# Expert results added to the output rows by accumulating transfers, with GpSimd's small work moved and a third result bank, in a two-layer transformer kernel

## The chip, the cores and the metric

The kernel runs as one program on one NeuronCore of a Trainium2 chip. The metric is the device time of one execution in microseconds (us). The engines are named as in the profile: PE is TensorE (PEld its weight loads), DVE is VectorE, ACT is ScalarE, POOL is GpSimd, SP is SyncE; SPq and POOLq are their DMA queues.

## The reference

128 sequences of 64 tokens with 128 features (8192 rows) pass through two layers. Each layer is an attention block and a feed-forward block, both with a residual.

```python
x = x + _L0_xattn_ref(_layernorm(x, axis=-1), ctx_1024, ...)   # cross attention, 16 heads
x = x + _L0_ffn_ref(_layernorm(x, axis=-1), ...)               # 8 choosers, each takes 8 tokens of a sequence
x = x + _L1_xattn_ref(_layernorm(x, axis=-1), ctx_1024, ...)   # self attention, cross attention, relu block
x = x + _L1_ffn_ref(_layernorm(x, axis=-1), ...)               # 16 routed experts and 2 shared ones
```

What the change touches is the end of the third line and the fourth. The third ends with a relu block (128 to 512 to 128 features) and a norm with scale `g3` and bias `b3`. In the fourth every token picks 2 of 4 expert groups, then 4 experts within them; its result is the weighted sum of those experts plus the shared ones:

```python
topk_idx, tw = _route(x, router_w, bias)
combine = (jax.nn.one_hot(topk_idx, E, dtype=tw.dtype) * tw[..., None]).sum(1)
h = jnp.einsum('td,edf->etf', x, gate_w)
u = jnp.einsum('td,edf->etf', x, up_w)
y = jnp.einsum('etf,efd->etd', jax.nn.silu(h) * u, down_w)
routed = jnp.einsum('etd,te->td', y, combine)
sh = jax.nn.silu(x @ sh_gate_w) * (x @ sh_up_w) @ sh_down_w
return (routed + sh).reshape(hidden_states.shape)
```

## The kernel before, in words

The 8192 rows are 16 groups of 512 rows (4 tiles of 128), and stay in SBUF as `x_res`. Four phases follow each other: `attention_phase` for the first attention, `choice_phase`, `attention_phase` again for the two attentions of the second layer (the second of them, `L.a == 2`, is the third attention layer of the program), and `late_phase`. Every engine has its own instruction list, written out in Python in the order in which it runs; semaphores tie the lists together. Nothing is scheduled by a tool, so the order on an engine is the order of the code and of the tables named below.

`late_phase` has three stages.

**The relu stage** (L1557, L1572 on PE) goes over the 16 groups. For a group, PE makes the two matmul layers; DVE adds the residual (`late_t`, L1706), takes mean and variance, scales (`late_zg`, L1720), and updates `x_res` (L1731); POOL takes the root (L1313) and, one group ahead, adds `b3` to the group's rows of `x_res` (`biased_x`, L1309). For the next norm POOL makes `late_veps`, `late_negmean`, the power and a product (`norm_power`, L1299 to L1304), ACT applies it (`rows_in`, L1401), and PE makes the router's logits (L1536).

**Routing** runs in four batches of 4 groups. `route(b, part)` is DVE work cut into 8 parts of 2 to 10 small instructions; `count` is two matmuls that rank the chosen groups (L1549, L1550); `find_slots` turns the counts into addresses; `make_table` says which expert group each tile of 512 sent rows belongs to. Tables (`ROUTE`, `COUNT_AT`, `PLACE_AT` for the relu stage, `ROUTE_S`, `COUNT_S`, `PLACE_S`, `TABLE_S` for the next one) set the group after which each piece stands. POOL sends each token's row to its two places in HBM buffers with indirect DMAs of 128 rows (`send`, L1342): batches 0 and 1 form chunk 0, batches 2 and 3 form chunk 1.

**The shared stage** makes the two shared experts for the 16 groups. Rows are split into a high and a low part for two-pass products: ACT `late_x_hi` (L1460), DVE `late_x_lo` (`low_rows`, L1995), then PE (L1581 to L1583, L1644). `add_shared` (L2042) adds the result to `x_res`.

**The expert stage** has 38 tiles, 19 of each chunk, of 4 experts each. SP loads a tile's weights (`late_wbuf`, 1 MB), `late_down` and rows. A job is one expert of one tile: six products on PE, ACT's silu, DVE's `product` (L2025), the output matmuls (L1630) into one of two PSUM banks, and the weighting into `late_acc` by ACT (L1475, first expert) or DVE (`weigh`, L2035). After a tile POOL writes its 512 result rows with four indirect DMAs to `done` in HBM (`give_back`, L1350); three `acc` buffers take turns. Each token has two rows in `done`. When a chunk is through, SP reads them back (`load_back`, L1243), DVE adds both (`add_back`, L2053 and L2055) and SP stores the group (`store_rows`, L1248): for chunk 0 during tiles 21 to 30, for chunk 1 after the last tile.

Of the kernel before, what the change touches and what calls it, by code (L numbers as in the profile page):

```python
# [35 lines left out]
for _n, _w in [("a0", ATTN_W), ("ident", P), ("headmask", 4), ("a1", ATTN_W), ("a2", ATTN_W),  # L36
# [4 lines left out]
               ("tileno", 32), ("four_ones", 4), ("treset4", 64), ("greset", 64),  # L41
# [73 lines left out]
def attention_phase(nc, ps, C, x_res, y_res, x_in, ctx_in, key_mask, run, ahead=(), setup=None, begun=None,  # L115
# [13 lines left out]
    with ExitStack() as ctx:  # L129
# [117 lines left out]
        if a == 0:  # L247
# [9 lines left out]
            qscale_copied = sem("qscale_copied")  # L257
        if sent:
# [54 lines left out]
        def _(pool):  # L313
# [17 lines left out]
            def with_bias(L, g, s, first):  # L331
# [620 lines left out]
RESULTS = 2 * NG * TOK  # L952

def tiles_at_most(c):
# [10 lines left out]
         10: (1, (0, 1)), 11: (1, (2, 3)), 12: (1, (4,)), 13: (1, (5,)), 14: (1, (6,)), 15: (1, (7,))}  # L966
COUNT_AT, PLACE_AT = {8: 0, 12: 1}, {9: 0, 15: 1}
# [10 lines left out]
BACK_AT = FROM[1] + 2  # L978

def late_phase(nc, ps, C, x_res, xw, y_res, gate_in, up_in, down_in, sent, done, parts, out):
# [6 lines left out]
    with ExitStack() as ctx:  # L988
        def sb(name, shape, dt=F32):
# [26 lines left out]
        RANK = ps[:, 7, 64:256]  # L1016
        TOTAL = ps[:, 7, 256:448]
# [3 lines left out]

        stats = sb("stats", [P, TILES, 6])
        mv = sb("mv", [P, 2, TILES, 2])
        veps = sb("veps", [P, TILES])
        negmean = sb("negmean", [P, TILES])
# [30 lines left out]
        order = sb("order", [P, EG * CT])  # L1056
# [27 lines left out]
        WB, DB, XR, AB, BB = 3, 3, 2, 3, 3  # L1084
# [7 lines left out]
        behind = sb("behind", [P, NTT, TILES])  # L1092
        to_i = sb("to_i", [P, NTT, TILES], I32)
        acc = sb("acc", [P, AB, TILES, D])

        back = [t.rearrange("p (t j d) -> p t j d", t=TILES, j=2) for t in (
            raw[:, 0].rearrange("p a e n -> p (a e n)"), raw[:, 1].rearrange("p a e n -> p (a e n)"),
            sb("back2", [P, TILES * 2 * D])[:, :])]
# [7 lines left out]
        x_biased = sem("x_biased")  # L1106
# [29 lines left out]
        NS = 14  # L1136
# [14 lines left out]
        to_partly = sem("to_partly")  # L1151
# [10 lines left out]
        back_here = [sem(f"back_here{i}_") for i in range(BB)]  # L1162
        first_added = sem("first_added")
        both_added = sem("both_added")
# [24 lines left out]
        def _(sp):  # L1189
# [45 lines left out]
            def load_back(g):  # L1235
                if g in (CHUNKS[0][0], CHUNKS[1][0]):

                    last = FROM[1] - 1 if g == 0 else NTT - 1
                    for i in range(AB):
                        sp.wait_ge(returned[i], uses(last, i, AB, 16 * TILES))  # L1240
                if g >= BB:
                    sp.wait_ge(both_added, g - BB + 1)
                sp.dma_start(back[g % BB], done[2 * TOK * g:2 * TOK * (g + 1), :].rearrange("(t p j) d -> p t j d", p=P, j=2)  # L1243
                             ).then_inc(back_here[g % BB], 16)

            def store_rows(g):
                sp.wait_ge(both_added, g + 1)
                sp.dma_start(out[g * TOK:(g + 1) * TOK, :].rearrange("(t p) d -> p t d", p=P), rows_of(x_res, g)  # L1248
                             ).then_inc(out_stored, 16)
# [10 lines left out]
            for i in (0, 1):  # L1260
                sp.wait_ge(parts_stored[i], 32)
            for tile in range(WB):
                load_weights(tile)
            for tile in range(DB):
                load_down(tile)
            for tile in range(XR):
                load_rows(tile)
            for tile in range(NTT):
# [7 lines left out]
                if 0 <= tile - BACK_AT < CHUNKS[0][1]:  # L1276
                    load_back(tile - BACK_AT)
# [1541 lines left out]
```

## Time and profile before

| | |
|---|---|
| time, median of 3 runs (range) | 1951.48 us (1943.09 to 1953.28) |
| the profiled execution: time, span | 1952.49 us, 1950.7 us |
| granted PE clock, mean | 0.967 of full speed |
| busy over the span: PE, DVE, ACT, POOL | 91%, 76%, 50%, 31% |
| relu stage, from about | 1288 us |
| shared stage, from about | 1441 us |
| expert stage, from about | 1549 us |
| last matmul ends | 1919 us |

The span is the profiled part of one execution; its own time is 1.8 us longer, and that is what the runs measure. The stage borders are the first matmul of each stage. A share of busy time is a mean over stages with different limits, so the rows below look at single stages.

### The profile page before, as it was taken

The page shows a single profiled execution, that of the slowest core. Times are in us where ns is not written, and L with a number is a line of the kernel's source. Part 1 is how long each engine was busy: PE and PEld are TensorE (multiplying, and loading weights), DVE is VectorE, ACT ScalarE, POOL GpSimd, SP SyncE. Part 2 cuts the span into 40 slices and gives each one's busy share as a digit, 9 for nine tenths or more (in the row PEclk, how much of TensorE's full clock was granted, in tenths as well). Part 3 has the DMA queues.
Part 4 walks back from the last instruction along what each step waited for, and adds up shares of the span by engine and source line. Part 5 has one row for each costly group of instructions (what it writes and reads, how often), then busy time and mean ns, then how long its engine had stood idle before and what let it go on. Part 6 is the DMA issues. An engine that isn't in the chain of part 4 may idle for free. (4 is left out here: it accounts for less than half of the span.)

```text
span 1950.7 us, 48736 instructions
## 1 busy us (share of the span) xinstructions
PE 1775.5 (91%) x18012; PEld 1356.2 (70%) x18012; DVE 1482.8 (76%) x4059; ACT 978.8 (50%) x2040; POOL 614.5 (31%) x754
## 2 busy tenths in 40 slices
PE   6999998688887999999999999989979999999993
PEld 4666666577774666666666666657667788888883
DVE  5777777677744888888888888867968877768874
ACT  4666664466663555555555545445545344434441
POOL 1111111111101223322322222245674467644432
PEclk8999999899997999999999999989989999999997
DMA  4010000000001121112001001003012366657854
GB/s 146 23 32 22 32 22 1 1 1 1 1 1 47 64 74 50 62 65 72 23 23 32 22 22 32 1 30 109 13 37 73 119 221 222 219 179 255 272 178 146
DMA packets 71778, 143.52 MB, mean 74 GB/s; under 512 B 8944, under 2 KB 35952, under 8 KB 66032
## 3 DMA queue, kind: packets, MB, share of 16 engines
q1 hardware_dynamic: 60656, 122.37, 19.3%
q0 software_dynamic: 11008, 19.68, 2.9%
q8 instruction: 65, 1.06, 0.2%
q14 instruction: 49, 0.40, 0.1%
HBM read 93.96 MB, written 48.05 MB: 73 GB/s over the span
## 5 line engine op out<-in xcount | busy, mean ns | idle before, releaser
L555 DVE TENSOR_REDUCE mx<-ps 128x8 f32<-128x512 f32 x384 | 262.0, 682 | 160.5 <-PE ps L775 160.5
L446 ACT ACTIVATE ex<-ps 128x512 f32<-128x512 f32 x384 | 230.2, 600 | 261.7 <-PE ps L796 259.8
L796 PE MATMUL ps<-pack,sh 128*128 128x128 f32 x1536 | 251.0, 286 | 31.7 <-DVE sh L557 30.9
L557 DVE TENSOR_TENSOR sh<-ps,mx 128x512 f32<-128x512 f32 x384 | 265.4, 691 | 13.2
L812 PEld LDWEIGHTS ps<-vblk,ex 128*64 128x64 f32 x6144 | 212.6, 139 | 65.6 <-issue 65.6
L812 PE MATMUL ps<-vblk,ex 128*64 128x32 f32 x6144 | 255.5, 226 | 0.0
L796 PEld LDWEIGHTS ps<-pack,sh 128*128 128x128 f32 x1536 | 169.2, 142 | 123.6 <-issue 65.6
L1464 ACT ACTIVATE late_hT<-ps 128x512 f32<-128x512 f32 x184 | 110.2, 599 | 273.1 <-PE ps L1583 273.1
L775 PE MATMUL ps<-kblk,qd 32*64 32x256 f32 x3072 | 205.7, 383 | 1.4 <-issue 1.4
L1350 POOL DMA_INDIRECT done<-late_acc,late_to_i x152 | 146.9, 966 | 158.4 <-DVE late_acc L2035 121.1
L413 ACT ACTIVATE kblk<-ps,bkm,pack 128x512 f32<-128x512 f32 x192 | 139.0, 783 | 20.7 <-PE ps L740 20.6
L1342 POOL DMA_INDIRECT sent<-rows_in,late_slot_i x128 | 124.7, 974 | 75.2 <-DVE late_x_lo L1995 41.6
L775 PEld LDWEIGHTS ps<-kblk,qd 32*64 32x64 f32 x3072 | 108.1, 133 | 52.6 <-issue 7.0
L2035 DVE SCALAR_TENSOR_TENSOR late_acc<-ps,late_w,late_acc 128x128 f32<-128x128 f32 x456 | 128.2, 343 | 11.6 <-ACT late_acc L1475 10.7
L1581 PE MATMUL ps<-late_x_lo,late_wbuf 128*128 128x512 f32 x304 | 132.9, 437 | 1.4 <-DVE late_x_lo L1995 1.4
L2025 DVE TENSOR_TENSOR late_hT<-ps,late_hT 128x512 f32<-128x512 f32 x123 | 84.5, 687 | 50.7 <-PE ps L1583 47.1
L1583 PE MATMUL ps<-late_x_hi,late_wbuf 128*128 128x512 f32 x304 | 119.9, 394 | 0.0
L1582 PE MATMUL ps<-late_x_hi,late_wbuf 128*128 128x512 f32 x304 | 119.3, 393 | 0.0
L1630 PEld LDWEIGHTS ps<-late_down,late_hT 128*128 128x128 f32 x808 | 105.6, 191 | 8.3 <-issue 0.3
L348 POOL TENSOR_TENSOR zg<-z,pack 128x256 f32<-128x256 f32 x64 | 40.9, 639 | 216.6 <-DVE z L600 216.6
L1630 PE MATMUL ps<-late_down,late_hT 128*128 128x128 f32 x808 | 106.4, 275 | 0.1
L452 ACT ACTIVATE onT<-ps,pack 128x256 f32<-128x256 f32 x96 | 45.5, 474 | 105.9 <-PE ps L821 105.9
(317 smaller groups left out, 3437.1 us busy)
## 6 DMA issues: line engine op xcount, KB each, us to landing
late_wbuf<-parts SPq DMA_DIRECT2D x38, 1024.0 KB, 6.3
sent<-rows_in SPq DMA_DIRECT2D x24, 592.0 KB, 3.7
late_rows<-sent SPq DMA_DIRECT2D x38, 296.0 KB
late_down<-in_down SPq DMA_DIRECT2D x38, 256.0 KB, 2.8
ctxT<-in_ctx SPq DMA_DIRECT2D x32, 256.0 KB, 2.9
late_raw<-done SPq DMA_DIRECT2D x11, 512.0 KB, 4.8
sent<-rows_in SPq DMA_DIRECT2D x6, 888.0 KB, 5.1
x_res<-in_x SPq DMA_DIRECT2D x16, 256.0 KB, 2.9
```

The source lines that it names most:

```text
L413: last = nc.scalar.activation(kblk[:, s, :, j, :], by_batch(bank), ACT.Identity, bias=L.bkm[:, j:j + 1], scale=headmask[:, j:j + 1])
L446: nc.scalar.activation(ex[:, u % 2], UB[u % 4].rearrange("p (c n) -> p c n", n=P), ACT.Exp).then_inc(e_ready, 1)
L555: nc.vector.tensor_reduce(mx[:, u % 2], sc, AX.X, ALU.max).then_inc(max_done, 1)
L557: nc.vector.tensor_tensor(sh[:, u % 4].rearrange("p (h k) -> p h k", k=S), sc, mx[:, u % 2].unsqueeze(2).broadcast_to((P, HH, S)), ALU.sub ...
L775: last = nc.tensor.matmul(outs[w][64 * b:64 * b + 64, t * HQ * S:(t + 1) * HQ * S], qd[rows, s, n * S:(n + 1) * S], kblk[rows, s, n].rearr ...
L796: last = nc.tensor.transpose(UB[u % 4][:, c * P:(c + 1) * P], sh[:, u % 4, c * P:(c + 1) * P], ident)
L812: last = nc.tensor.matmul(OB[m][64 * b:64 * b + 64, col:col + 32], ex[:, u % 2, c, b * S:(b + 1) * S], vblk[:, s, 2 * (2 * m + t) + b, pai ...
L1342: nc.gpsimd.indirect_dma_start(sent[c], bass.IndirectOffsetOnAxis(slot_i[:, j, t:t + 1], 0), xw[:, t, :], None).then_inc(sent_off[c], 16)
L1350: nc.gpsimd.indirect_dma_start(done, bass.IndirectOffsetOnAxis(to_i[:, tile, t:t + 1], 0), acc[:, tile % AB, t, :], None).then_inc(returne ...
L1581: nc.tensor.matmul(out, hi, x_lo[:, n % 2], start=True, stop=False)
L1630: last = nc.tensor.matmul(YB[k % 2][:, t * D:(t + 1) * D], act_[job % 3][:, t * P:(t + 1) * P], down[:, tile % DB, e], start=True, stop=True)
L2035: last = V.scalar_tensor_tensor(acc[:, tile % AB, t], y[:, t], w5[:, tile % 3, t, e:e + 1], acc[:, tile % AB, t], ALU.mult, ALU.add)
```

## The change

- **Results.** `done`, `load_back` and `add_back` go. SP stores each group of `x_res` to the output as soon as its shared experts are in (10 groups before the first weights, 4 after them, 2 after the first rows).
- **GpSimd's work.** `b3` is added in the third attention layer, behind `xb` of the same group. `late_veps` and `late_negmean` go to DVE.
- **Routing.** Batch 1 takes one part for each group, and its last parts, its count and `find_slots` move into the shared stage; batch 2 takes one part for each group, chunk 0's table comes at group 12 instead of 7; batch 3's parts 3 to 7, its count, `find_slots` and chunk 1's table move into the expert tiles 0 to 8 (`ROUTE_T`, `PLACE_T`, `TABLE_T`).
- **`low_rows(0)`**, the first group's low part, stands in the last group's relu step.
- **Banks.** The output matmuls of the experts take three PSUM banks in turn; batch 3's counts use the bank of the turned rows.

```diff
 ROUTE = {6: (0, (0, 1, 2)), 7: (0, (3, 4)), 8: (0, (5, 6)), 9: (0, (7,)),
-         10: (1, (0, 1)), 11: (1, (2, 3)), 12: (1, (4,)), 13: (1, (5,)), 14: (1, (6,)), 15: (1, (7,))}
-COUNT_AT, PLACE_AT = {8: 0, 12: 1}, {9: 0, 15: 1}
+         10: (1, (0,)), 11: (1, (1,)), 12: (1, (2,)), 13: (1, (3,)), 14: (1, (4,))}
+COUNT_AT, PLACE_AT = {8: 0}, {9: 0}
...
-ROUTE_S = {1: (2, (0, 1)), 2: (2, (2, 3)), 3: (2, (4,)), 4: (2, (5,)), 5: (2, (6, 7)),
-           8: (3, (0, 1)), 9: (3, (2, 3)), 10: (3, (4,)), 11: (3, (5,)), 12: (3, (6, 7))}
-COUNT_S, PLACE_S, TABLE_S = {4: 2, 11: 3}, {6: 2, 13: 3}, {7: 0, 14: 1}
+ROUTE_S = {0: (1, (5,)), 1: (1, (6, 7)), **{3 + i: (2, (i,)) for i in range(8)}, 13: (3, (0,)), 14: (3, (1,)), 15: (3, (2,))}
+COUNT_S, PLACE_S, TABLE_S = {0: 1, 7: 2}, {2: 1, 11: 2}, {12: 0}
+ROUTE_T = {0: (3, (3,)), 1: (3, (4,)), 2: (3, (5,)), 3: (3, (6,)), 4: (3, (7,))}
+COUNT_T, PLACE_T, TABLE_T = 1, {5: 3}, {8: 1}
...
+                if L.a == 2:
+
+                    xs = tiles_of(x_res, L.own(g))
+                    nc.gpsimd.tensor_tensor(xs, xs, across(C["b3"], TILES), ALU.add).then_inc(biased, 1)
...
+            for g in range(STORED_W):
+                store_rows(g)
             for tile in range(WB):
                 load_weights(tile)
             for tile in range(DB):
                 load_down(tile)
+            for g in range(STORED_W, STORED_R):
+                store_rows(g)
             for tile in range(XR):
                 load_rows(tile)
+            for g in range(STORED_R, NG):
+                store_rows(g)
...
+                if tile == 0:
+
+                    pool.wait_ge(out_stored, 16 * NG)
+                else:
+
+                    pool.wait_ge(returned[(tile - 1) % AB], uses(tile - 1, (tile - 1) % AB, AB, 16 * TILES))
                 for t in range(TILES):
-                    nc.gpsimd.indirect_dma_start(done, bass.IndirectOffsetOnAxis(to_i[:, tile, t:t + 1], 0),
-                                                 acc[:, tile % AB, t, :], None).then_inc(returned[tile % AB], 16)
+                    nc.gpsimd.indirect_dma_start(out, bass.IndirectOffsetOnAxis(to_i[:, tile, t:t + 1], 0),
+                                                 acc[:, tile % AB, t, :], None, bounds_check=NG * TOK - 1, oob_is_err=False,
+                                                 compute_op=ALU.add).then_inc(returned[tile % AB], 16)
...
+                if g == NG - 1:
+                    low_rows(0)
                 if fill:
                     route(fill[0], fill[1][:1])
...
-            for g in range(*CHUNKS[1]):
-                add_back(g)
```

On DVE, at the border from the relu stage to the shared stage, the rows of before run as follows; `late_x_lo` from `late_x_hi` is `low_rows(0)`, the first input of the shared stage's products, and the rows from L1904 to L1939 are `find_slots(1)`.

```order
L1720 SCALAR_TENSOR_TENSOR late_zg<-late_t,late_r_mv,pack 128x128 x4
L1869 TENSOR_REDUCE late_wsum<-late_ggt 128x16
L1871 TENSOR_SCALAR late_wsume<-late_wsum 128x16
...
L1731 SCALAR_TENSOR_TENSOR x_res<-late_zg,late_rs,x_res 128x128 x4
L1741 BN_STATS late_stats<-x_res 128x6 x4
L1747 BN_AGGR late_mv<-late_stats 128x2 x4
L1904 SCALAR_TENSOR_TENSOR late_order<-pack,late_gin 128x64
L1910 TENSOR_TENSOR rows_in<-late_order,pack 128x16x4
...
L1939 CAST late_slot_i<-late_slot 128x2x16
L1995 TENSOR_TENSOR late_x_lo<-ps,late_x_hi 128x512
L2025 TENSOR_TENSOR late_hT<-ps,late_hT 128x512
```

The same place now:

```order
L1705 SCALAR_TENSOR_TENSOR late_zg<-late_t,late_r_mv,pack 128x128 x4
L1979 TENSOR_TENSOR late_x_lo<-ps,late_x_hi 128x512
L1712 RECIPROCAL late_rs<-late_se 128x4
L1717 SCALAR_TENSOR_TENSOR x_res<-late_zg,late_rs,x_res 128x128 x4
L1727 BN_STATS late_stats<-x_res 128x6 x4
L1733 BN_AGGR late_mv<-late_stats 128x2 x4
L1736 TENSOR_SCALAR late_negmean<-late_mv 128x4
L1737 TENSOR_SCALAR late_veps<-late_mv 128x4
L2004 TENSOR_TENSOR late_hT<-ps,late_hT 128x512
L1979 TENSOR_TENSOR late_x_lo<-ps,late_x_hi 128x512
L2004 TENSOR_TENSOR late_hT<-ps,late_hT 128x512
L1838 TENSOR_TENSOR late_one_ex<-late_ggt,late_top 128x256
```

`low_rows(0)` stands right behind `late_zg`; the end of batch 1's routing and `find_slots(1)` stand later, behind the first products.

On PE, at the end of relu group 12, before:

```order
L1572 MATMUL ps<-pack,late_hT 128x128 x16
L1525 MATMUL ps<-pack,rows_in 128x128 x4
L1549 MATMUL ps<-late_gin,pack 128x64
L1550 MATMUL ps<-late_gin,ones 128x64
L1557 MATMUL ps<-late_yT,pack 128x512 x4
```

and now:

```order
L1547 MATMUL ps<-pack,late_hT 128x128 x16
L1500 MATMUL ps<-pack,rows_in 128x128 x4
L1532 MATMUL ps<-late_yT,pack 128x512 x4
L1489 MATMUL ps<-pack,rows_in 128x128 x4
L1511 MATMUL ps<-pack,late_xnT 128x16 x4
```

The two counting matmuls of batch 1 are gone from there; they stand behind the products of the shared stage's first group.

On SP's queue the program before ends with reads of `done` and stores:

```order
L1243 DMA late_back<-done 128x4x256
L1243 DMA late_raw<-done 128x4x256 x2
L1243 DMA late_back<-done 128x4x256
L1248 DMA out<-x_res 128x4x128
...
L1243 DMA late_raw<-done 128x4x256
L1248 DMA out<-x_res 128x4x128 x4
L988 UNCONDITIONAL_BRANCH
```

Now it ends with the last tile's loads, and the stores stand around the first loads of the expert stage (the rows between, which only fetch table entries, are left out):

```order
L1234 DMA out<-x_res 128x4x128 x10
...
L1208 DMA late_wbuf<-parts 128x2048
...
L1215 DMA late_down<-in_down 128x512
L1234 DMA out<-x_res 128x4x128 x4
...
L1228 DMA late_rows<-sent 128x592
L1234 DMA out<-x_res 128x4x128 x2
```

Nothing is read back any more, and the first tile's rows (`late_rows`) stand behind 14 stores and the loads of three tiles.

## Rows read from the trace of the kernel before

**Rows 1.** Busy share and instructions of each engine over the span.
```profile
PE 1775.5 (91%) x18012; PEld 1356.2 (70%) x18012; DVE 1482.8 (76%) x4059; ACT 978.8 (50%) x2040; POOL 614.5 (31%) x754
```

**Rows 2.** Stretches: length, busy PE, PEld, DVE, ACT, POOL, PE clock, DMA share, GB/s.
```profile
1441.00:1549.00 108.00, 90.27 (x556) 76.90 (x556) 86.51 (x255) 42.95 (x74) 55.65 (x62) 0.95 0.24 80
1549.00:1725.00 176.00, 174.81 (x1092) 155.65 (x1092) 131.25 (x376) 71.50 (x164) 118.90 (x124) 1.00 0.63 199
...
1916.00:1950.70 34.70, 2.84 (x22) 2.32 (x20) 14.96 (x29) 0.66 (x3) 5.73 (x6) 0.61 0.61 195
```

**Rows 3.** The chain that ended last, near its end: start us, us, what.
```profile
1924.56 2.23 DMA done<-late_acc,late_to_i
...
1946.37 0.69 DVE x_res L2055
```

**Rows 4.** Timeline: SP's first read-back after the last tile.
```profile
1926.86 0.38 SPq L1243 DMA_DIRECT2D late_back<-done  x1
```

**Rows 5.** Timeline: DVE and PE at the start of the shared stage.
```profile
1442.07 1.14 DVE L1720 SCALAR_TENSOR_TENSOR late_zg<-late_t,late_r_mv,pack 128x128 f32<-128x128 f32 x4
1447.21 0.26 DVE L1904 TENSOR_TENSOR_SCAN late_order<-pack,late_gin 128x64 f32<-128x64 f32 x1
1450.59 0.69 DVE L1995 TENSOR_TENSOR late_x_lo<-ps,late_x_hi 128x512 fp32r<-128x512 f32 x1 [0.16 <-DVEq L1941]
1451.33 0.80 PE L1581 MATMUL ps<-late_x_lo,late_s_gate_hi 128*128 128x512 f32 x1 [9.57 <-DVE late_x_lo L1995]
...
1456.96 0.39 PE L1581 MATMUL ps<-late_x_lo,late_s_gate_hi 128*128 128x512 f32 x1
```

**Rows 6.** Timeline: POOL's sends released by `low_rows` of three successive shared groups.
```profile
1517.92 0.96 POOL L1342 DMA_INDIRECT sent<-rows_in,late_slot_i  x1 [2.16 <-DVE late_x_lo L1995]
...
1527.73 0.96 POOL L1342 DMA_INDIRECT sent<-rows_in,late_slot_i  x1 [2.25 <-DVE late_x_lo L1995]
```

**Rows 7.** Timeline: PE in relu groups 11 to 14.
```profile
1388.03 3.60 PE L1557 MATMUL ps<-late_yT,pack 128*128 128x512 f32 x8
...
1396.94 3.60 PE L1557 MATMUL ps<-late_yT,pack 128*128 128x512 f32 x8
...
1408.86 0.69 PE L1549 MATMUL ps<-late_gin,pack 128*128 128x64 f32 x2 [2.85 <-DVE late_gout L1834]
...
1409.77 6.43 PE L1557 MATMUL ps<-late_yT,pack 128*128 128x512 f32 x8
...
1422.88 1.45 PE L1557 MATMUL ps<-late_yT,pack 128*128 128x512 f32 x3
```

**Rows 8.** Timeline: DVE, one routing part in the shared stage.
```profile
1524.22 0.42 DVE L1849 TENSOR_TENSOR late_one_ex<-late_ggt,late_top 128x256 f32<-128x256 f32 x1
...
1525.59 0.69 DVE L1855 TENSOR_TENSOR_SCAN late_ggt<-pack,late_part 128x256 f32<-128x256 f32 x1
```

**Rows 9.** DMA issues (KB each, median us to landing), and the stretch of the first loads.
```profile
late_wbuf<-parts SPq DMA_DIRECT2D x38, 1024.0 KB, 6.3
...
1510.00:1520.00 10.00, 8.04 (x49) 6.38 (x48) 9.62 (x32) 2.97 (x6) 4.64 (x5) 1.00 0.81 315
```

**Rows 10.** Timeline: POOL over one expert tile of chunk 0.
```profile
1592.20 0.96 POOL L1350 DMA_INDIRECT done<-late_acc,late_to_i  x1 [0.99 <-DVE late_acc L2035]
...
1595.99 0.95 POOL L1350 DMA_INDIRECT done<-late_acc,late_to_i  x1 [0.30 <-issue]
...
1601.75 0.95 POOL L1350 DMA_INDIRECT done<-late_acc,late_to_i  x1 [1.02 <-DVE late_acc L2035]
```

**Rows 11.** Timeline: the change from chunk 0 to chunk 1.
```profile
1722.87 0.96 POOL L1342 DMA_INDIRECT sent<-rows_in,late_slot_i  x1 [0.30 <-issue]
...
1728.92 0.67 PE L1596 MATMUL ps<-pack,late_rows 128*128 128x128 f32 x4 [4.55 <-DMA late_rows<-sent]
```

**Rows 12.** The add of `b3` (groups: busy, mean ns), and POOL's longest waits, 700 to 1285 us.
```profile
L1309 POOL TENSOR_TENSOR x_res<-x_res,pack 128x512 f32<-128x512 f32 x16 | 17.5, 1092 | 23.6 <-DVE late_t L1706 22.6 <-POOLq L61 1.0
...
POOL zg L348 <- DVE z L600: 191.0, 58, 6.7
```

More of the change, by code:

```diff
@@ L1015, in late_phase @@
         LOGITS = ps[:, 7, 0:TILES * E]
-        RANK = ps[:, 7, 64:256]
-        TOTAL = ps[:, 7, 256:448]
+        RANK = [ps[:, 6 if b == 3 else 7, 64:256] for b in range(len(BATCHES))]
+        TOTAL = [ps[:, 6 if b == 3 else 7, 256:448] for b in range(len(BATCHES))]
         GB_ = [ps[:, i, :] for i in (0, 1)]
@@ L1233, in load_rows @@
                              ).then_inc(rows_loaded[tile % XR], 16)
[L1235 to L1244, printed above, removed]
             def store_rows(g):
-                sp.wait_ge(both_added, g + 1)
+                sp.wait_ge(shared_added, g + 1)
                 sp.dma_start(out[g * TOK:(g + 1) * TOK, :].rearrange("(t p) d -> p t d", p=P), rows_of(x_res, g)
@@ L1500, in _ @@
                     silu(SH * NG + tile * GE + e)
+                    if e == 0 and tile == COUNT_T + 1:
+                        copy_counts(3)
                     if e == 2 and tile + 1 < NTT:
@@ L1659, in _ @@
                 if REST_AT <= g < REST_AT + 3:
-                    logits(NG - 3 + g - REST_AT, len(COUNT_AT))
+                    logits(NG - 3 + g - REST_AT, len(COUNT_AT) + sum(at < g for at in COUNT_S))
                     if g < REST_AT + 2:
@@ L1663, in _ @@
                 if g in COUNT_S:
[L1664 removed]
+                    count(COUNT_S[g], NG - 3 if g < REST_AT else NG)
             shared_rows(NG - 1)
@@ L1673, in _ @@
                     if e == 1 and tile + 1 < NTT:
+                        if tile == COUNT_T + 1:
+                            pe.wait_ge(counts_read, 4)
                         turn_rows(NG + tile + 1)
+                if tile == COUNT_T:
+                    pe.wait_ge(x_split, NG + tile + 2)
+                    count(3, NG)
             expert_rows(NTT * GE - 2)
@@ L2012, in own_weights @@
                 dve.wait_ge(w5_ready, tile + 1)
-                result = w5[:, tile % 3, :, GE]
-                V.tensor_scalar(behind[:, tile, :], result, float(RESULTS), float(TOK * tile), ALU.is_ge, ALU.mult
-                                ).then_inc(to_partly, 1)
-                dve.wait_ge(to_partly, tile + 1)
-                V.tensor_tensor(to_i[:, tile, :], behind[:, tile, :], result, ALU.add).then_inc(to_ready, 1)
+                V.tensor_copy(to_i[:, tile, :], w5[:, tile % 3, :, GE]).then_inc(to_ready, 1)
             def product(k):
@@ L2062, in _ @@
                     find_slots(PLACE_AT[g])
-            low_rows(0)
             for g in range(NG):
@@ L2089, in _ @@
                         own_weights(tile + 1)
-                if 0 <= tile - BACK_AT - 1 < CHUNKS[0][1]:
-                    add_back(tile - BACK_AT - 1)
+                    if e == 1 and tile in ROUTE_T:
+                        route(*ROUTE_T[tile])
+                    if e == 1 and tile in PLACE_T:
+                        find_slots(PLACE_T[tile])
+                    if e == 1 and tile in TABLE_T:
+                        make_table(TABLE_T[tile])
             for k in range(GE * NTT - 3, GE * NTT):
                 weigh(k)
-            for g in range(*CHUNKS[1]):
-                add_back(g)
 def choice_phase(nc, ps, C, x_res, wqkv, woe, w_loaded, begun):
@@ L2736, in build @@
         attention_phase(nc, ps, C, x_res, y_res, x_in, ctx_in, key_mask, (1, 2), sent=sent, empty=xw[:, 0:TILES])
-        done = nc.dram_tensor("done", (RESULTS + NTT * TOK, D), F32, kind="Internal").ap()
         parts = nc.dram_tensor("parts", (EG, P, 4 * GE * D), F32, kind="Internal").ap()
-        late_phase(nc, ps, C, x_res, xw, y_res, gate_in, up_in, down_in, sent, done, parts, out)
+        late_phase(nc, ps, C, x_res, xw, y_res, gate_in, up_in, down_in, sent, parts, out)
 def kernel(**inputs):
```

128 lines of the change are left out of this document (44 added, 84 removed).

## The prediction

> **What bounds the kernel now.** I began with the busy shares [rows 1]: PE has 91% of the span, so wherever PE runs without gaps a change on another engine is worth nothing, and the question is where PE stands still. The stretches [rows 2] show it. In the first half of the expert stage PE is busy 174.8 of 176 us: a wall. In the shared stage it is busy 90.3 of 108 us. After 1916 us it has almost nothing to do for 34.7 us. The chain that ended last [rows 3] says what fills that tail: result DMA, read-back, two adds, and so on to a last add at 1946.37. The timeline then gave the two stops of PE ahead of the expert stage [rows 5, 7] and the one inside it [rows 11].
>
> **The tail.** The last result DMA is issued at 1924.56, for 0.96 us as its kind takes [rows 10], so until 1925.52; SP's first read-back starts at 1926.86 [rows 4]. It waits for the landing, so that came 1.34 us behind the issue's end. All after 1926.86, up to the span's end at 1950.7, is read-back, add and store of chunk 1: 23.8 us, and it goes. In its place stands only what an accumulating landing takes longer. No row shows an accumulating transfer. Below, nothing longer: 23.8 us are saved. Above I let the whole DMA step of 2.23 us [rows 3] come twice more: 19.4. I take 22.5: one landing of 1.34 us more, nearer the plain end, since a DMA moves only 64 KB.
>
> **The border to the shared stage.** PE waits 9.57 us for the first `late_x_lo` [rows 5], which stands behind the end of batch 1's routing, the relu step's end and `find_slots(1)` (1447.21 to 1450.59). Now it stands behind `late_zg`, which ends at 1443.21. With 0.69 us of its own, PE starts at about 1444 instead of 1451.33. But the products of the next group need `low_rows(1)`, which comes after the relu step's end on DVE: from 1443.9 about 3.2 us as before (1443.21 + routing end 1.4 to 1447.21), two new small instructions (0.26 us is the nearest row, so at most 0.5), then one product and `low_rows(1)`, 0.69 each: 1449.2, where before it was 1456.96. I take 7.5 us; bounds 5 (another engine late) and 9.6 (the whole wait).
>
> **The relu stage.** Its groups come every 8.91 us (1388.03 to 1396.94), PE without a gap. From 1396.94 to 1422.88 two groups take 25.94 instead of 17.82: 8.1 us lost [rows 7]. The count of batch 1 waits 2.85 us for DVE's `late_gout`, and behind the gap the eight matmuls that take 3.60 take 6.43. The count goes to the shared stage, so the stop and what follows it go. What DVE gets instead, two small instructions a group, lies beside PE, which sets the pace; without that cover it would be 16 x 0.5 = 8 us. I take 7.5, bounds 0 and 8.1.
>
> **The rest of the shared stage.** Of 17.7 us without PE [rows 2], 9.6 are the border's. 8.1 remain. Two groups with one routing part each take (1527.73 - 1517.92) / 2 = 4.9 us each [rows 6], while the 15 groups from 1456.96 to 1549 take 92, or 6.1. So groups with two parts, with `find_slots` and a table are the slow ones. Now each group has one piece, and DVE loses five parts of about 2.1 us (1524.22 to 1526.28, [rows 8]), a `find_slots` of 3.4 and a table to the expert stage, and takes two or three parts and a `find_slots` from the relu stage. I take the 8 us of idle PE; bounds 0 and 15 x (6.1 - 4.9) = 18.
>
> **The first tile.** Chunk 0's table comes at group 12, some three groups (15 us) and 3 us of ends before the first expert product. In that time SP's queue takes three tiles of weights and downs (3.15 and 0.79 MB), four stores (1.05 MB) and the rows (0.3 MB): 5.3 MB, at 315 GB/s [rows 9] 16.8 us, and a landing of 2 us on top. The rows are wanted 2 us ahead of the product, so they are about 3 late, and a stop of that size has been followed by matmuls at 0.63 to 0.80 instead of 0.39 for 5 us [rows 5, 11]: 2 more. I take +5, bounds 0 and +9. The other stores lie where DMA is busy 24% [rows 2].
>
> **The expert stage.** Tiles come every 9.55 us [rows 10]. DVE is busy 131.25 of 176 [rows 2], so 2.4 us a tile are free: a part of 2.1 fits, `find_slots` and the table go 1 us over, which the next tile takes up. Hidden: 0; all on the path: five parts, 3.4 and about 3, together 17. I take +1.5. The third bank lets weighting lag one job more. PE never waits on banks there, so alone it is worth 0.
> POOL: a tile's four result DMAs and three sends leave 0.99 - 0.30 = 0.69 us [rows 10]. The sends matter: the last is issued at 1722.87 and PE waits 4.55 us for it [rows 11]. The new wait asks for the landing of the tile before. That tile's last issue ends at 1596.94, the next first one starts at 1601.75: 4.8 us of cover, against a landing of 1.34. If an issue grows by x, 4x - 0.69 per tile add up over 17 tiles. Below: x = 0. Above: the 0.96 us go on a source and a target for each row; the output row as one more source makes it half as long again, x = 0.48 (an estimate): 1.23 x 17 = 21 us. I take +3, near the plain end, because result rows of 128 numbers and sent rows of 148 both take 0.96 [rows 10, 11], so their data does not set it.
> A rule speaks against that. The Trainium skill (Collectives: The Full Stack, The bandwidth ceiling: the fold count and why AG ≠ RS ≠ AR) says that an add on the way needs two source reads and so two read descriptors for one write, where a copy has one. If POOL wrote three for two, the term would be the upper bound, +21, and the sum 1935. No row here shows an accumulating DMA, so the trace can't say; this is the first rival.
>
> **`b3`.** The add costs 1.09 us [rows 12], 16 times in the third attention layer, where POOL waits 191 us for DVE's z alone. Behind it stand the root and scale of the same group. Hidden: 0; all on the path: 17.5. I take +0.5; taking it out of the relu stage gives nothing, since PE sets the pace there.
>
> **Sum.** -22.5 - 7.5 - 7.5 - 8 + 5 + 1.5 + 3 + 0.5 = -35.5 from the profiled execution's 1952.49: 1917. The median, 1951.48, is 1.0 lower; that is inside the runs' spread, and I stay at 1917.
>
> **Rivals.**
> *POOL's issue grows.* The output row as a second source makes an issue 1.44 us instead of 0.96. Then 4 x 0.48 - 0.69 = 1.23 us per tile over 17 tiles, 21 us, stand at the chunk change in place of my 3: 1935. For it: POOL has only 0.69 us left. [...] Chance 0.15.
> *Landings set the pace (slower).* Each tile must wait for the landing before it. Four issues take 4.74 us (1592.20 to 1596.94), so a tile takes 4.74 + L at least, and L above 4.8 slows all 37 successive tiles by L - 4.8. At L = 5.7 my gain is gone (37 x 0.9 = 34); above 6.0 the kernel is slower. A read of the output row before its write, done row by row, could give L = 8: 37 x 3.2 = 118, so 2035. Against: 1.34 now. Chance 0.11.
> *Only the tail.* The first rows come 9 us late and the shared stage keeps its 8 us: 1917 + 4 + 8 = 1929. For it: 5.3 MB in 18 us. Chance 0.15.
> *More.* The shared stage reaches 4.9 us in every group: 10 us more, 1907 or less. Chance 0.06. The rest, 0.53, is my forecast's, 1908 to 1926.
>
> **How the numbers follow.** Less than 0.5% (9.8 us) can't be told from no change, so faster is below 1941.7: the forecast, the more, the tail-only case and most of the first rival, 0.84. Same, 1941.7 to 1961.2: the first rival's and the landing's edges, 0.06. Slower: 0.10. The range leaves out the landing case and the end of "more": 1902 to 1942.
>
> **What would show it.** After the last result DMA nothing but its landing, and the span ending 2 to 4 us later; PE's first shared product within 3 us of the last relu matmul, and no count in relu group 12; tiles still 9.55 us apart; result DMAs at 0.96 us; a wait for `late_rows` at the first tile of 2 to 6 us, and one at the chunk change of 4 to 8 us. Wrong would make it above all POOL waiting for landings between tiles, and DMA issues above 1.13 us.

## The result and the profile after

The changed kernel is slower: 1995.76 us, median of 10 runs (1983.19 to 2002.31), against 1948.68 us for the kernel before on the same chip (1942.63 to 1958.20). The ratio is 1.024, 95% interval 1.021 to 1.026. The profiled execution of the changed kernel took 1988.85 us, with a span of 1987.1 us, against 1952.49 and 1950.7 before; what follows compares these two traces. The medians lie 47.1 us apart and the two spans 36.4: the profiled execution of the changed kernel was faster than its median, that of the kernel before slower than its own. Where the other 11 us go no trace shows.

Where the 36.4 us of span came in is read from the starts of a few matmuls in both traces, which run the same 18012 matmuls. A row is the distance from its first matmul to that of the next row. In this count the first relu matmul of before starts at 1285.1 us and the first shared product at 1451.3; of the stage borders given ahead, about 1288 is 3 us late, and about 1441 is where PE's relu work ends.

| stretch | before | after | difference |
|---|---|---|---|
| start to the first relu matmul | 1285.1 | 1295.5 | +10.4 |
| relu stage, first to last matmul of its first layer | 149.7 | 138.1 | -11.6 |
| border, to the first shared product | 16.5 | 9.1 | -7.4 |
| shared stage, to its last up product | 92.7 | 86.7 | -6.0 |
| first tile, to the first expert product | 5.5 | 12.1 | +6.6 |
| first chunk's 19 tiles, to PE's first work on the second chunk's rows | 179.4 | 220.1 | +40.7 |
| second chunk's 19 tiles, to the last matmul | 190.0 | 194.9 | +4.9 |
| tail, to the span's end | 31.8 | 30.6 | -1.2 |

So up to the first shared product the kernel was 8.6 us ahead, and the expert stage lost everything. The page of the changed kernel: the software DMA queue (packets, MB, share of 16 engines), and POOL's two groups of indirect DMAs (busy us, mean ns, idle before).

```profile
span 1987.1 us, 48795 instructions
...
PE 1789.0 (90%) x18012; PEld 1365.0 (69%) x18012; DVE 1453.3 (73%) x4017; ACT 978.4 (49%) x2040; POOL 699.1 (35%) x722
...
q0 software_dynamic: 28032, 18.13, 6.2%
...
L1327 POOL DMA_INDIRECT out<-late_acc,late_to_i x152 | 238.3, 1568 | 129.6 <-DMA out<-late_acc,late_to_i 49.3
...
L1313 POOL DMA_INDIRECT sent<-rows_in,late_slot_i x128 | 126.0, 984 | 69.7 <-issue 34.3
```

POOL has fewer instructions than before [rows 1] and is busy longer. An adding issue takes 1.57 us where a result DMA took 0.96 [rows 10]; the sends still take 0.98. The timeline of POOL over two tiles of the first chunk shows what that makes of a tile:

```profile
1558.93 1.62 POOL L1327 DMA_INDIRECT out<-late_acc,late_to_i  x1 [9.94 <-DVE late_acc L2014]
1560.86 1.58 POOL L1327 DMA_INDIRECT out<-late_acc,late_to_i  x1 [0.30 <-issue]
...
1566.46 1.00 POOL L1313 DMA_INDIRECT sent<-rows_in,late_slot_i  x1 [0.30 <-issue]
...
1570.32 1.61 POOL L1327 DMA_INDIRECT out<-late_acc,late_to_i  x1 [0.30 <-issue]
...
1581.85 1.61 POOL L1327 DMA_INDIRECT out<-late_acc,late_to_i  x1 [0.38 <-issue]
```

From 1558.93 to 1570.32 and to 1581.85 there is no idle time but the 0.30 to 0.38 us between two issues: 11.4 and 11.5 us a tile, against 9.55 before [rows 10]. POOL has become the slowest engine, and the sends of the second chunk's rows stand in its queue between the adds. PE's longest wait answers to it, in PE's timeline at the chunk change:

```profile
1761.55 1.09 PE L1571 MATMUL ps<-pack,late_rows 128*128 128x128 f32 x4 [25.64 <-DMA late_rows<-sent]
```

The stop was 4.55 us [rows 11] and is 25.64. Ahead of it PE already loses time, as the waits of 1540 to 1990 us show (us in total, times, longest; of the last row 9.5 us fall in the first chunk):

```profile
DVE late_acc L2014 <- ACT late_acc L1448: 65.6, 35, 7.0
ACT late_acc L1448 <- DMA out<-late_acc,late_to_i: 54.3, 16, 6.9
POOL out L1327 <- DMA out<-late_acc,late_to_i: 49.3, 18, 4.4
...
PE ps L1608 <- ACT late_acc L1448: 11.7, 7, 3.6
```

Read upwards this is a chain: PE waits for a bank that weighing has not emptied, DVE's weighing waits for ACT's first weighing of the tile, and ACT for the landing of an earlier tile's adds, whose three buffers are all on their way.

In the second chunk POOL has no sends left, and the new wait shows. While PE stood still POOL had caught up: at 1765.73 it waits for weighing again. POOL's timeline at the start of the second chunk, in its middle and at the very end:

```profile
1765.73 1.61 POOL L1327 DMA_INDIRECT out<-late_acc,late_to_i  x1 [9.41 <-DVE late_acc L2014]
...
1842.35 1.56 POOL L1327 DMA_INDIRECT out<-late_acc,late_to_i  x1 [5.26 <-DVE late_acc L2014]
...
1950.86 1.56 POOL L1327 DMA_INDIRECT out<-late_acc,late_to_i  x1 [0.31 <-issue]
1955.03 1.56 POOL L1327 DMA_INDIRECT out<-late_acc,late_to_i  x1 [2.61 <-DMA out<-late_acc,late_to_i]
...
1964.84 1.56 POOL L1327 DMA_INDIRECT out<-late_acc,late_to_i  x1 [2.65 <-DMA out<-late_acc,late_to_i]
...
1974.02 1.56 POOL L1327 DMA_INDIRECT out<-late_acc,late_to_i  x1 [2.03 <-DMA out<-late_acc,late_to_i]
...
1979.61 1.56 POOL L1327 DMA_INDIRECT out<-late_acc,late_to_i  x1 [0.31 <-issue]
```

At the end a tile's first issue waits 2.6 us behind the last issue of the tile before: 1955.03 to 1964.84 is 9.8 us, still above PE's 9.55. Earlier it waits 2.6 to 5.3 us, while weights are loaded and DMA is busy 73% (the last three numbers are granted clock, DMA share, GB/s):

```profile
1761.00:1950.00 189.00, 187.15 (x1152) 165.71 (x1153) 136.32 (x388) 74.33 (x172) 110.33 (x71) 0.99 0.73 182
```

The profile names DVE for the 5.26 us, but DVE had weighed that tile 10 us before, and the code has no other wait left there than the landing. From 1765.73 to 1974.02 the 20 tiles take 10.4 us each. So POOL's lateness at the end was made in the second chunk, by issues and landings. The last matmul starts at 1956.48; POOL has then just begun on one tile and has two more to hand over. The tail that the read-backs had filled [rows 2, 3] is filled by POOL.

The other edits did much of what they should. At the border:

```profile
1440.80 1.17 DVE L1705 SCALAR_TENSOR_TENSOR late_zg<-late_t,late_r_mv,pack 128x128 f32<-128x128 f32 x4
...
1441.90 0.68 DVE L1979 TENSOR_TENSOR late_x_lo<-ps,late_x_hi 128x512 fp32r<-128x512 f32 x1
...
1442.63 0.80 PE L1556 MATMUL ps<-late_x_lo,late_s_gate_hi 128*128 128x512 f32 x1 [2.13 <-DVE late_x_lo L1979]
...
1538.97 1.09 PE L1571 MATMUL ps<-pack,late_rows 128*128 128x128 f32 x4 [5.91 <-DMA late_rows<-sent]
```

`low_rows(0)` follows `late_zg` at once, and PE waits 2.13 us instead of 9.57 [rows 5]. The last row is the stop at the first tile.

One loss lies before the relu stage, where the prediction had put half a microsecond. The stretch of 50 us at the end of the third attention layer, before the change and after it (the last three numbers are granted clock, DMA share, GB/s):

```profile
1250.00:1300.00 50.00, 38.39 (x386) 26.55 (x383) 30.50 (x95) 16.77 (x31) 13.44 (x20) 0.83 0.09 30
```

```profile
1250.00:1300.00 50.00, 40.69 (x356) 27.91 (x356) 27.47 (x83) 11.90 (x22) 11.97 (x17) 0.59 0.10 27
```

PE's clock is at half speed for 17 us of this stretch before and for 41 us after: it fell at 1272 before, and falls at 1258 now (half speed is 1.2 GHz, full speed 2.4). Around that time PE had short pauses in both: it was busy 8.3 of the 10 us from 1260 before and 8.8 of the 10 us from 1250 after. In both the clock rises again in the first matmuls of the relu stage. PE, no less busy than before, gets through 356 matmuls instead of 386.

### The profile page after: what moved, and what is told of

It is laid out like the page before. It is cut to its first block and busy times, and to the rows that moved or that the text cites. A ratio compares the mean times of both kernels' runs of the same rounds, so it can differ in the third digit from the quotient of the medians.

```text
span 1987.1 us, 48795 instructions
## 1 busy us (share of the span) xinstructions
PE 1789.0 (90%) x18012; PEld 1365.0 (69%) x18012; DVE 1453.3 (73%) x4017; ACT 978.4 (49%) x2040; POOL 699.1 (35%) x722
## 3 DMA queue, kind: packets, MB, share of 16 engines
q0 software_dynamic: 28032, 18.13, 6.2%
## 5 line engine op out<-in xcount | busy, mean ns | idle before, releaser
L1327 POOL DMA_INDIRECT out<-late_acc,late_to_i x152 | 238.3, 1568 | 129.6 <-DMA out<-late_acc,late_to_i 49.3
```

The lines of the kernel that those rows point to most:

```text
L1327: nc.gpsimd.indirect_dma_start(out, bass.IndirectOffsetOnAxis(to_i[:, tile, t:t + 1], 0), acc[:, tile % AB, t, :], None, bounds_check=NG * ...
```

## The experiments

Three questions: what makes the issue long and what does that alone cost; is the rest of the change worth keeping; and which part of the rest earns what. Each ratio is to the kernel before, run on the same chip, with its 95% interval. The edits are cut to their main lines.

### e1 and e2: the add or the bounds check

The changed result DMA has two new things, an add and a bounds check. One run takes out the add, the other the check.

```diff
 nc.gpsimd.indirect_dma_start(out, ..., acc[:, tile % AB, t, :], None,
-    bounds_check=NG * TOK - 1, oob_is_err=False, compute_op=ALU.add)
+    bounds_check=NG * TOK - 1, oob_is_err=False)              # e1
+# e2: target done, of NG * TOK + TOK rows
+nc.gpsimd.indirect_dma_start(done, ..., acc[:, tile % AB, t, :], None, compute_op=ALU.add)
```

> The changed kernel with the add taken out of the result DMAs: they overwrite the output's rows, so that the output lacks sums; the bounds check, the indices and all waits stay. Two theories of why an issue takes 1.57 us instead of 0.97. The add's theory: the output row as a second source costs the time, so the issue falls to 0.97 and the release behind a tile's last issue from 2.6 to 1.3 us; POOL then needs 4 x 1.27 + 3 x 1.28 = 8.9 us a tile and keeps up with PE's 9.55, the stop at the chunk change is 3 to 8 us instead of 25.6, the tail behind the last matmul some 10 to 12 us instead of 30, and the time about 1925. The bounds check's theory: the issue stays at 1.57, POOL stays at 11.4 us a tile in the first chunk, the stop at the chunk change stays above 18, and the time is 1970 or more.

> The changed kernel with the add kept and the bounds check taken out: the result DMAs add into a DRAM tensor with 512 spare rows behind the output's 8192, where the unfilled rows go; the output keeps only x and the shared experts. The add's theory: issue 1.57, release 2.6 us behind a tile's last issue, time within 8 us of the changed kernel's 1989. The bounds check's theory: issue 0.97, POOL 8.9 us a tile in the first chunk, time 1925 to 1935.

e1 took 1932.25 us, ratio 0.989 (0.986 to 0.992); e2 took 1990.88, ratio 1.019 (1.016 to 1.022). The software queue and the result DMAs of e1:

```profile
q0 software_dynamic: 11008, 18.12, 2.7%
...
L1327 POOL DMA_INDIRECT out<-late_acc,late_to_i x152 | 149.7, 985 | 160.0 <-DVE late_acc L2013 100.2
```

and of e2:

```profile
q0 software_dynamic: 28032, 19.68, 6.9%
...
L1327 POOL DMA_INDIRECT done<-late_acc,late_to_i x152 | 238.2, 1567 | 135.5 <-DMA done<-late_acc,late_to_i 53.3
```

It is the add. Without it the issue takes 0.985 us with the check in place, and with it 1.567 without the check. The packets go with it: 28032 against 11008 over 152 issues is 112 packets more for each issue of 128 rows. By their sizes in the traces, an adding issue of e2 moves 128 packets of one row (512 bytes), a plain one of the kernel before 16 packets of eight rows (4096 bytes). In e1 the first chunk takes 183.8 us, near what the prediction had for the changed kernel, so the add costs 36.3 us there. The tail is 15.9, above the 10 to 12 that were expected, and so is the time.

### e3: the wait for the landing alone

```diff
-nc.gpsimd.indirect_dma_start(out, bass.IndirectOffsetOnAxis(...), ..., compute_op=ALU.add)
+nc.gpsimd.indirect_dma_start(done if tile % 2 else out, bass.IndirectOffsetOnAxis(...), ..., compute_op=ALU.add)
-    else: pool.wait_ge(returned[(tile - 1) % AB], uses(tile - 1, ...))
+    if tile > 1: pool.wait_ge(returned[(tile - 2) % AB], uses(tile - 2, ...))
```

> The changed kernel with two targets: odd tiles add into a second DRAM tensor, so that a tile waits for the landing of the tile two before and no longer for the last one; the output lacks the odd tiles. If the issues alone make POOL late in the first chunk, POOL still needs 4 x 1.87 + 3 x 1.29 = 11.3 us a tile there and the stop at the chunk change stays at 20 to 26 us; in the second chunk a tile needs only 7.5 us of POOL, so its backlog goes, PE's waits for banks there go (4 us), and the tail behind the last matmul falls from 30 to about 13: 1965 to 1972. If the landing waits set the first chunk's pace, the stop at the chunk change falls below 12 us and the time below 1955.

1962.65 us, ratio 1.006 (1.003 to 1.008). The waits of e3 from 1530 us on:

```profile
PE ps L1571 <- DMA late_rows<-sent: 27.6, 2, 22.9
...
POOL done L1327 <- DVE late_acc L2014: 27.6, 9, 9.3
```

The stop at the chunk change stays at 22.9 us: in the first chunk it is the issues alone that make POOL late. The second chunk takes 189.6 us, as before the change, and the tail 16.4. Against the changed kernel's span e3 wins 26.5 us and e1 52 (by the ratios 1.8% and 3.5%): the landing wait is about half of what the add costs, and all but some 5 us of that lies behind the first chunk. In the tail issue and wait decide together, since e1 and e3 each halve it.

### e4 and e5: the change without its result path

e4 is the changed kernel with the old result path (scratch tensor, read-back, two adds). e5 has b3 with GpSimd in the relu stage again as well.

```diff
 # e4, against the changed kernel
-nc.gpsimd.indirect_dma_start(out, ..., compute_op=ALU.add)
+nc.gpsimd.indirect_dma_start(done, ..., acc[:, tile % AB, t, :], None)
+load_back(g); add_back(g); store_rows(g)          # as before the change
 # e5, besides
-if L.a == 2: nc.gpsimd.tensor_tensor(xs, xs, across(C["b3"], TILES), ALU.add)
+biased_x(g + 1)                                   # in POOL's relu loop
```

> All of the change but its result path: the results go to the scratch tensor by plain writes, are read back and added as before; b3, the routing table, the small numbers, the first low_rows and the third bank are as in the changed kernel. If the result path alone made the changed kernel slower, the rest keeps what the changed kernel's trace showed up to its expert stage: attention +10 us, relu stage -12, border -7, shared stage -6, and the first tile +3 to +6, with the chunk change at 4 to 8 us, the rows two to a slot as before, and the tail of 31.6 us back: 1938 from 1950.7, a ratio of 0.99 to 0.996. If the rest of the change was also worth nothing, the time is 1950 or more.

> As the kernel with the old result path, and b3 added by GpSimd in the relu stage again, as before the change. If the b3 add in the third attention layer is what makes that layer 2.7 us longer and lets the granted clock fall to half 14 us earlier at its end (7.5 us more), the half-clock stretch there is 17 us again instead of 41, the attention part is as long as before, and the time is 10 us below the kernel with the new b3: about 1928. If the clock's fall is chance, or the relu stage needs GpSimd free of b3, the two are within 3 us of each other, or this one is the slower.

e4: 1942.68 us, ratio 0.996 (0.994 to 0.998). e5: 1937.15 us, ratio 0.994 (0.992 to 0.996). Both are a little faster than before: the intervals leave out 1, by less than 1%. So the rest of the change does pay, but less than expected (1938 and 1928). In e5 the end of the third attention layer is as it was before the change (the 50 us that answer to those above, 5 us later in this execution):

```profile
1255.00:1305.00 50.00, 38.37 (x386) 26.53 (x383) 30.53 (x95) 16.77 (x31) 13.46 (x20) 0.83 0.10 30
```

From the program's 6001st matmul to the first relu matmul it takes 636.4 us before, 636.4 to 636.9 in the seven profiles with b3 in the relu stage, and 647.1 in all six with b3 in the attention layer. Chance is out. Against it stands that with the new routing the border is 2.3 us shorter when GpSimd is free of b3 (9.1 against 11.4), so 8 us net; between the medians of e4 and e5 it is 5.5. Why PE's clock falls sooner was not settled: the rows show only that the layer runs 2.7 us later by then.

### e6 and e7: adds in the second chunk alone

```diff
+if tile == FROM[1]: pool.wait_ge(own_stored, 16 * 8)
+if tile > FROM[1]: pool.wait_ge(returned[(tile - 1) % AB], ...)
+    first chunk: indirect_dma_start(done, ..., None)
+    second chunk: indirect_dma_start(out, ..., bounds_check=NG * TOK - 1, oob_is_err=False, compute_op=ALU.add)
```

> The rest of the change as in the kernel with the old result path, and the result path split: the first chunk's 19 tiles write plainly into the scratch tensor and are read back, as before; the second chunk's 19 tiles, where GpSimd has no sends, add into the output's rows, each behind the landing of the tile before. An issue of 1.57 us and a release of 2.6 us make 4 x 1.87 - 0.3 + 2.6 = 9.8 us of GpSimd a tile, against PE's 9.55: the last tile's adds are 4 us late or a little more. The stop at the chunk change stays as short as before (4 to 8 us), and the tail behind the last matmul is 4 + 7.5 + 2.6 + 3.5 = 17 to 20 us instead of 31.6: 12 us below the kernel with the old result path, about 1926. If read-backs and stores of the first chunk make the adds land later than 3.5 us, GpSimd falls behind by a us a tile and the tail is as long as before.

> The split result path and b3 by GpSimd in the relu stage again: both gains together, if they are two: 22 us below the kernel with the old result path and the new b3, about 1916, a ratio near 0.982.

e6: 1958.70 us, ratio 1.005 (1.003 to 1.007). e7: 1949.97 us, ratio 1.000 (0.998 to 1.002). Both expectations failed, in the way that the last sentence of the first one named. First issues of a tile in e6, from POOL's timeline:

```profile
1796.44 1.55 POOL L1355 DMA_INDIRECT out<-late_acc,late_to_i  x1 [7.08 <-DVE late_acc L2054]
...
1808.10 1.55 POOL L1355 DMA_INDIRECT out<-late_acc,late_to_i  x1 [4.54 <-DMA out<-late_acc,late_to_i]
...
1820.99 1.55 POOL L1355 DMA_INDIRECT out<-late_acc,late_to_i  x1 [5.78 <-DMA out<-late_acc,late_to_i]
...
1925.00 1.55 POOL L1355 DMA_INDIRECT out<-late_acc,late_to_i  x1 [2.61 <-DMA out<-late_acc,late_to_i]
```

The stretch with the first chunk's read-backs and stores (the last three numbers are clock, DMA share, GB/s):

```profile
1740.00:1840.00 100.00, 99.24 (x616) 87.42 (x615) 81.36 (x226) 39.37 (x91) 52.50 (x35) 1.00 0.88 247
```

With DMA busy 88% a landing takes 5.8 us instead of 2.6, and 7.1 at 1796.44, where DVE had again been done for 10 us; the tiles from 1808.10 to 1820.99 are 12.9 us apart, the second chunk takes 201.9 us instead of 190.1, and POOL ends as late as ever: the tail is 30.5. The split path lost 16 us where 12 were to be won. The read-backs are not the whole of it. The changed kernel has none, and its landings too take up to 5.3 us while the second chunk's weights are loaded; in both kernels POOL begins on the last tile 14.9 us after it is weighed. The 9.8 us a tile of the expectation hold only for the last tiles.

### e8 to e11: the parts of the rest, undone one by one in e5

e8 puts the routing into the groups of before; e9 puts `low_rows(0)` behind the whole relu stage; e10 gives the experts' results two banks; e11 gives GpSimd the two small numbers again.

```diff
 # e8: ROUTE, COUNT_AT, PLACE_AT, ROUTE_S, COUNT_S, PLACE_S, TABLE_S as before; ROUTE_T = {}
 # e9
-    if g == NG - 1: low_rows(0)     # in relu_step, behind late_zg
+low_rows(0)                         # behind the relu loop
 # e10
-YT = [ps[:, i, :] for i in (4, 5, 7)]
+YT = YB                             # and k % 2 for k % 3
 # e11, POOL's norm_power
+nc.gpsimd.tensor_scalar(veps[:, :], mv[:, s, :, 1], EPS, None, ALU.add)
+nc.gpsimd.tensor_scalar(negmean[:, :], mv[:, s, :, 0], -1.0, None, ALU.mult).then_inc(var_eps, 1)
```

> The fastest kernel so far (old result path, b3 by GpSimd in the relu stage, all else of the change), with the routing in the groups of before: two parts in several groups, the second batch's count in relu group 12, its slots behind the relu stage, both tables in the shared stage, nothing in the tiles. Prediction's steps: the count's stop in the relu stage (7.5 us) and the uneven shared stage (6 to 8) come back, 13 to 16 us over the 1937 of that kernel, and the first tile's stop gets a little shorter. Rival: the gain was that of GpSimd's lighter relu stage and of the first low_rows, and the routing's place counts for less than 5 us.

> The fastest kernel so far, with the first low_rows behind the whole relu stage on VectorE, as before the change. If the border's gain of 7 us is that of the early low_rows, PE's first shared product comes 7 us later and the time is 1944. If it is that of the second batch's routing and slots, which no longer stand ahead of low_rows there, the late place costs only the rest of the relu step: the first product 3 us later, of which the next group's low_rows, also behind the relu step, takes back some: 1 to 3 us in the time.

> The fastest kernel so far with two banks for the experts' results, as before. PE never waited for these banks before the change, so: no difference beyond 2 us. If the third bank carries the routing parts that now stand in the tiles, PE waits for weighing in the first nine tiles and the time is 3 us or more above 1937.

> The fastest kernel so far with the two small numbers of each group's norm on GpSimd again. If GpSimd's load in the relu stage counts (the relu stage was 2.5 us longer with b3 on GpSimd), the relu stage is 2 to 5 us longer; if only PE's work and the count's stop set it, nothing changes beyond 1 us.

| run | time, us | ratio (interval) | relu | border | shared | first tile | first chunk |
|---|---|---|---|---|---|---|---|
| before | | 1 | 149.7 | 16.5 | 92.7 | 5.5 | 179.4 |
| e5 | 1937.15 | 0.994 (0.992 to 0.996) | 138.2 | 11.4 | 87.6 | 7.5 | 181.4 |
| e8 old routing | 1948.03 | 1.000 (0.998 to 1.002) | 147.2 | 9.1 | 98.8 | 5.5 | 179.0 |
| e9 late `low_rows` | 1941.53 | 0.996 (0.994 to 0.998) | 138.3 | 16.0 | 87.0 | 7.8 | 182.8 |
| e10 two banks | 1936.12 | 0.993 (0.991 to 0.996) | 137.9 | 11.7 | 87.4 | 7.9 | 182.7 |
| e11 old small numbers | 1943.43 | 0.996 (0.994 to 0.998) | 138.4 | 13.0 | 88.4 | 7.5 | 184.1 |

The routing's place is worth 9.0 us in the relu stage and 11.2 in the shared stage and costs 2.3 at the border, 2.0 at the first tile and 2.4 in the first chunk: 13.5 by the stretches, 11 by the medians. The count's stop is there again in e8, longer than before:

```profile
PE ps L1551 <- DVE late_gout L1851: 4.7, 1, 4.7
```

e8 has the early `low_rows` too, and shows what that is worth without the new routing: the border is 7.4 us shorter than before, the shared stage 6.1 longer. DVE has the same work to do a little later, which would explain it; that was not tested by itself. On the new routing it is worth 4.6 at the border and 4 in the time, between the two expectations. The third bank is worth nothing that can be told. The small numbers on GpSimd cost nothing in the relu stage, 1.6 us at the border and 0.8 in the shared stage; the 6 us between the medians are more than these and fit neither expectation, and the intervals of e5 and e11 overlap, so their size stays open.

### e12: the sends

```diff
-on_way = send_next(SENDS_1 if tile else SENDS_0, on_way)     # 6, then 3 a tile
+on_way = send_next(SENDS_T[tile], on_way)                    # SENDS_T = [18] + [1] * 5 + [3] * 11 + [0] * 2
```

> The fastest kernel so far (old result path, b3 by GpSimd in the relu stage, all else of the change), with GpSimd's sends of the tile stage spread otherwise: 18 in tile 0 (instead of 6), 1 in each of the tiles 1 to 5, then 3 a tile, so that the last of the 128 goes out in tile 16 instead of 17. If the stop of 4.4 us at the chunk change is the last sends and their landing, as the prediction took it, the stop goes to under 1 us and the time falls 4 us, to about 1933. If 18 sends (23 us) ahead of the first tile's result rows hold up weighing, or the stop is bound by something else that comes with the chunk, the time stays within 2 us of 1937 or rises.

1929.33 us, ratio 0.990 (0.987 to 0.993). The waits of PE for `late_rows` in e12 from 1520 us on are one, at the first tile:

```profile
PE ps L1599 <- DMA late_rows<-sent: 1.9, 1, 1.9
```

The stop of 4.4 us at the chunk change is gone. The two chunks take 4.6 us less than in e5, which is the gain expected. The medians lie 8 us apart; in the two traces another 7.7 us lie ahead of the relu stage, where the two programs are the same, so only the 4.6 are shown as the sends' gain. This kernel has the lowest median of all and is 1% faster than the kernel before (its interval still overlaps that of e10): the old result path, b3 where it was, the new routing, the early `low_rows`, the small numbers on VectorE, and sends one tile earlier.

## Why the prediction was wrong

Both things that the prediction named as making it wrong above all came: DMA issues above 1.13 us, and POOL waiting for landings between tiles.

- **The step that failed is the one on POOL in the expert stage.** It took the accumulating issue at "+3, near the plain end", because rows of 128 and of 148 numbers both take 0.96 us. That shows that 80 bytes more a row do not lengthen an issue; it says nothing about an add. The issue is 1.57 us (e1, e2), x is 0.60 to 0.61 and lay above the upper bound of 0.48. By the prediction's own formula, 4 x 0.61 - 0.69 = 1.75 us a tile over 17 tiles is 30 us; the first chunk lost 40.7 us, 36.3 of them by the add (e1), and 21.1 in the longer stop at its end. The Trainium skill (Collectives: The Full Stack, The bandwidth ceiling: the fold count and why AG ≠ RS ≠ AR) says of a collective's reduce step that its add needs two source reads and so two read descriptors where a copy has one. Taken over to this issue, that rule gives an estimate of 1.44 us, and it pointed the right way; the trace has 1.57, 1.62 times the plain one.
- **The same cause took the tail.** The step "it goes" (22.5 us) let POOL be on time at the last matmul. The tail fell by 1.2 us, because POOL begins on the last tile 14.9 us after it is weighed, with 10.4 us a tile in the second chunk for PE's 9.55. The rival with slow landings had the right form, 4.74 + L; with the issue of 1.57 the floor is 7.15 + L (1974.02 to 1981.17 above), and L = 2.6 is already enough to pass 9.55. Its L = 8 had no row behind it; the runs show 2.0 to 7.1. Two rivals, each priced with the other at its plain value, came true together. Even without the add the tail was 15.9 us and not 9.3 (e1): in e1 and in e3 the span ends 8.0 and 5.9 us behind the last issue, which the prediction had counted at 2 to 4.
- **The border** was right: -7.4 for -7.5, and it is the place of `low_rows(0)` that does it (16.0 with that late, e9). Its working has a small slip: 1443.21 and 1.4 to 1447.21 are 2.6 us and not 3.2. That most of the gain comes back in the shared stage unless the routing moves too (e8) the prediction did not see.
- **The relu stage** was mis-sized, -11.6 for -7.5. The two groups that it named gave all of their 8.1 us: they take 8.9 each now. The bound was too low because of another group, number 5 of 0 to 15, which it did not see: it took 12.0 us before, with PE's clock at half for 3.4 us, and takes 8.9 to 9.1 in all 13 other profiles. No single edit undone brings that back, and with one trace of the kernel before its cause stays open.
- **The rest of the shared stage**: -6.0 for -8, inside the bounds. **The first tile**: +6.6 for +5; with no stores ahead of its rows it is +2 (e4, e5), so the stores are two thirds of it.
- **The pieces in the tiles** cost 2 to 4 us with the old result path (e4, e5 against e8), for +1.5; the third bank 0, as said.
- **b3** was mis-sized, +10.4 for +0.5, inside the upper bound of 17.5. The layer runs 2.7 us later by the time the clock falls; the larger part is PE's clock, which no row of before could price and which the step left out.

From the forecast of -35.5 us to the 36.4 of the two spans it is 71.9: 36.2 in the first chunk, 21.3 in the tail, 9.9 at b3 and 4.9 in the second chunk, while the rest nearly cancels. Without the tail, POOL and b3 the prediction's terms come to -16.5 us. The kernel with these edits but without the early stores, e5, is 12 us faster than before by the medians, and 17.8 from the first relu matmul on in the two traces.

## What to carry to other kernels

In this case an accumulating scatter was dearer than a plain one at the issue (1.57 us for 0.97) and at the landing (2.0 and more for 1.3); measure both on the queue that will issue it, and compare the sum for a tile with what the other engines need for a tile, because a queue that is over by 20%, as here, pays everywhere that something stands behind it. Measure the landing while the other loads run, and not at the quiet end. When a wait for a landing follows an issue, the two add up: rivals that each look harmless must be priced together. A gain at one stage border is only kept if the work that was moved away has room where it lands.

## What the runs showed of the hardware

- An indirect DMA of 128 rows of 512 bytes with an add: 1.57 us to issue instead of 0.97 to 0.99, and 128 packets of one row where the plain one has 16 of eight rows. A following issue that waits for its landing stands 2.0 to 2.7 us behind its end with DMA busy 12 to 31%, up to 5.3 us with DMA busy 73%, and up to 7.1 with 88%.
- The same code up to the 6001st matmul took 643.5 to 653.9 us in 14 profiles; in them PE's clock stands at half speed for 44 us (the shortest) to 79 us (the longest) up to there. The runs of one kernel differ by a like amount (1942.63 to 1958.20 before).
- An add of 1.09 us, 16 times, on an engine that was busy 157 of 550 us there, moved the point at which PE's clock falls, in each of six profiles, and the same 24 us of half clock came with it. From 1260 to 1285 PE is then busy all 25 us at half speed.
